# A state-space scan stage: who weighs the states, who normalizes, and where the logarithm's last steps run

## The edit

GpSimd weighs all 8 pairs, straight from the loaded rows of C; the copy of C to PSUM is gone, and its two PSUM banks become a second buffer for the products of enter. C has 4 slots, the states have a ring of 3. GpSimd evaluates 3 of the polynomial's later coefficients where it had 6, and VectorE 5 where it had 2; VectorE's steps are written to the PSUM bank that then takes dt x. From batch 3 on ScalarE normalizes, in two passes of four instructions (subtract the mean, then scale), one round ahead of where VectorE did it. On TensorE the preparation's products stand ahead of the pair's additions, and one of them a pair earlier.

```diff
...
+STATS_LINKS = 3 + RSQRT_LINKS
+
+
 def finish_stats(dve, link, k, batches):
...
          0.10543623566627502, -0.05637361481785774, 0.019542528316378593, -0.0031760570127516985)
-LOG_DVE = 2
+LOG_DVE = 5
 LOG_LINKS = 2 * (len(LOG1P) - 2 - LOG_DVE) + 1
...
         self.dve_stats, self.dve_pre, self.pool_log = sem("s_dve_stats"), sem("s_dve_pre"), sem("s_pool_log")
+        self.centred = sem("s_centred")
         self.act_passed, self.pool_passed = sem("s_act_passed"), sem("s_pool_passed")
...
+    def centre(self, act, b):
+        act.wait_ge(self.dve_stats, (1 if b < 4 else 2) * STATS_LINKS)
+        act.wait_ge(self.xT_done, b)
+        for c in range(TILES):
+            ins = act.activation(self.xn[:, c, :], self.k.x[:, b * TILES + c, :], ACT.Identity, bias=self.k.stats[:, b * TILES + c, 1:2])
+        ins.then_inc(self.centred, 1)
+
+    def spread(self, act, b):
+        act.wait_ge(self.centred, b - 2)
+        for c in range(TILES):
+            ins = act.activation(self.xn[:, c, :], self.xn[:, c, :], ACT.Copy, scale=self.k.rstd[:, b * TILES + c:b * TILES + c + 1])
+        ins.then_inc(self.xn_ready, 1)
+
     def stats(self, dve, batches):
...
         finish_stats(dve, chain.link, self.k, batches)
+        part = slice(batches[0] * TILES, (batches[-1] + 1) * TILES)
+        chain.link(dve.tensor_scalar(self.k.stats[:, part, 1], self.k.stats[:, part, 0], -1.0, None, ALU.mult))
         self.stats_chained += chain.n
...
+    def log_steps(self, dve, b, before=()):
+        dve.wait_ge(self.poly_ready, b + 1)
+        for s, n in before:
+            dve.wait_ge(s, n)
+        link = Chain(dve, self.dve_pre, b * LOG_DVE).link
+        for n, c in enumerate(LOG1P[LOG_DVE - 1::-1]):
+            link(dve.scalar_tensor_tensor(self.dtxb[:, :], self.dtxb[:, :] if n else self.pl[:, :], c, self.ee[:, :], ALU.add, ALU.mult))
+
     def step_length(self, dve, b):
-        dve.wait_ge(self.poly_ready, b + 1)
-        link = Chain(dve, self.dve_pre, b * LOG_DVE).link
-        for c in LOG1P[LOG_DVE - 1::-1]:
-            link(dve.scalar_tensor_tensor(self.pl[:, :], self.pl[:, :], c, self.ee[:, :], ALU.add, ALU.mult))
-        dve.scalar_tensor_tensor(self.dt[:, b % 2, :], self.zb[:, b % 2, :], 0.0, self.pl[:, :], ALU.max, ALU.add).then_inc(self.dt_ready, 1)
+        dve.scalar_tensor_tensor(self.dt[:, b % 2, :], self.zb[:, b % 2, :], 0.0, self.dtxb[:, :], ALU.max, ALU.add).then_inc(self.dt_ready, 1)
         dve.wait_ge(self.dt_ready, b + 1)
...
                 if ends(r, 1):
+                    front.log_steps(dve, 0)
                     front.step_length(dve, 0)
...
     PAIRS = N // 2
-    HALF = PAIRS // 2
+    C_RING = 4
+    C_USES = PAIRS // C_RING
+    HS_RING = 3
     with ExitStack() as ctx:
...
         nA, diag, hT, dt, dtxb = k.nA, front.diag, front.hT, front.dt, front.dtxb
-        brow, crow = sb("brow", [P, 2, 2, S]), sb("crow", [P, 2, 2, S])
+        brow, crow = sb("brow", [P, 2, 2, S]), sb("crow", [P, C_RING, 2, S])
         dA = sb("dA", [P, 2, 2, S])
...
         yb, postb = ps("yb"), front.pre2
-        cb, dBx = ps("cb", 2), ps("dBx", 2)
-        hs_even = k.gate_a0[:, :, :].rearrange("p b d -> p (b d)")
+        dBx = [ps(f"dBx{i}", 2) for i in range(2)]
+        states = [k.gate_a0[:, :, :].rearrange("p b d -> p (b d)"), flat(hs[:, 0, :, :]), flat(hs[:, 1, :, :])]
         zeroed = sem("s_zeroed")
-        b_loaded, c_loaded = [sem(f"b_loaded{s}") for s in range(2)], [sem(f"c_loaded{s}") for s in range(2)]
-        dA_ready, dBx_ready, scan_done, ch_ready, pool_ch_ready, y_acc, yg_ready, out_done, x_ready = (
-            sem("s_" + n) for n in ("dA_ready", "dBx_ready", "scan_done", "ch_ready", "pool_ch_ready", "y_acc", "yg_ready", "out_done", "x_ready"))
-        c_copied = sem("c_copied")
+        b_loaded, c_loaded = [sem(f"b_loaded{s}") for s in range(2)], [sem(f"c_loaded{s}") for s in range(C_RING)]
+        dA_ready, dBx_ready, scan_done, ch_ready, y_acc, yg_ready, out_done, x_ready = (
+            sem("s_" + n) for n in ("dA_ready", "dBx_ready", "scan_done", "ch_ready", "y_acc", "yg_ready", "out_done", "x_ready"))
         act_passed = front.act_passed
         block = ctx.enter_context(nc.Block())
-        CREDITS = {x_ready: 1, y_acc: 4, ch_ready: 1, pool_ch_ready: 2, dBx_ready: 2, scan_done: 2, c_copied: 1, yg_ready: 1}
+        CREDITS = {x_ready: 1, y_acc: 4, ch_ready: 2, dBx_ready: 2, scan_done: 2, yg_ready: 1}
+
+        def same_states(m):
+
+            return m - HS_RING if m >= HS_RING else max(n for n in range(PAIRS) if n % HS_RING == m) - PAIRS
+
         def rounds(eng, step):
-            for r0, r1 in ((0, 1), (1, 2), (2, 3), (3, 4), (4, B - 2), (B - 2, B - 1), (B - 1, B), (B, B + 1)):
+            for r0, r1 in ((0, 1), (1, 2), (2, 3), (3, 4), (4, 5), (5, 6), (B - 2, B - 1), (B - 1, B), (B, B + 1)):
                 on = dict(ahead=r0 + 2 < B, back=r0 < B - 1, main=r0 < B, post=r0 >= 1)
...
                 def load(tile, m, first, loaded):
-                    sp.dma_start(tile[:, m % 2, :, :].rearrange("p j s -> p (j s)"),
-                                 front.bc_dram[r, first + 2 * m:first + 2 * m + 2, :].rearrange("j s -> (j s)").partition_broadcast(P)).then_inc(loaded[m % 2], 16)
+                    slot = m % len(loaded)
+                    sp.dma_start(tile[:, slot, :, :].rearrange("p j s -> p (j s)"),
+                                 front.bc_dram[r, first + 2 * m:first + 2 * m + 2, :].rearrange("j s -> (j s)").partition_broadcast(P)).then_inc(loaded[slot], 16)
...
                     load(brow, m, 0, b_loaded)
-                    if post or m >= 2:
-                        if m % 2:
-                            sp.wait_ge(pool_ch_ready, r * HALF + m // 2 + 2)
-                        else:
-                            sp.wait_ge(c_copied, r * HALF + m // 2 + 1)
+                    if post or m >= C_RING:
+                        sp.wait_ge(ch_ready, r * PAIRS + m - C_RING + 1 + 2)
                     load(crow, m, N, c_loaded)
...
                 def weigh_states(m):
-                    i = m // 2
-                    pool.wait_ge(c_loaded[1], (r * HALF + i + 1) * 16)
-                    pool.wait_ge(scan_done, r * PAIRS + m + 1 + 2)
-                    pool.wait_ge(y_acc, r * PAIRS + m + 1)
-                    pool.tensor_tensor(flat(ch[:, m % 4, :, :]), flat(hs[:, i % 2, :, :]), flat(crow[:, 1, :, :]), ALU.mult).then_inc(pool_ch_ready, 1)
-
-                if back:
-                    front.log_start(pool, r + 1)
-                    poly_first(pool, front, chain)
-                    poly_more(pool, front, chain, LOG_MORE[0])
-                weigh_states(1)
-                if back:
-                    poly_more(pool, front, chain, *LOG_MORE[1:3])
-                weigh_states(3)
-                if back:
-                    poly_more(pool, front, chain, *LOG_MORE[3:5])
-                weigh_states(5)
-                if back:
-                    poly_more(pool, front, chain, *LOG_MORE[5:])
-                    poly_end(pool, front, chain)
-                weigh_states(7)
-                if back and post:
-                    split_weights(r - 1)
+                    q = r * PAIRS + m
+                    pool.wait_ge(c_loaded[m % C_RING], (r * C_USES + m // C_RING + 1) * 16)
+                    pool.wait_ge(scan_done, q + 1 + 2)
+                    pool.wait_ge(y_acc, q + 1)
+                    pool.tensor_tensor(flat(ch[:, m % 4, :, :]), states[m % HS_RING], flat(crow[:, m % C_RING, :, :]), ALU.mult).then_inc(ch_ready, 1)
+
+                for m in range(PAIRS):
+                    weigh_states(m)
+                    if back and m == 0:
+                        front.log_start(pool, r + 1)
+                        poly_first(pool, front, chain)
+                        poly_more(pool, front, chain, LOG_MORE[0])
+                    if back and m == 1:
+                        poly_more(pool, front, chain, LOG_MORE[1])
+                    if back and m == 2:
+                        poly_more(pool, front, chain, *LOG_MORE[2:])
+                        poly_end(pool, front, chain)
+                    if back and post and m == 6:
+                        split_weights(r - 1)
...
                 def add_pair(r, m):
-                    if m % 2:
-                        pe.wait_ge(pool_ch_ready, r * HALF + m // 2 + 1 + 2)
-                    else:
-                        pe.wait_ge(ch_ready, r * HALF + m // 2 + 1 + 1)
+                    pe.wait_ge(ch_ready, r * PAIRS + m + 1 + 2)
                     for j in range(2):
...
                 for m in range(PAIRS):
+                    if ahead and m == 1:
+                        front.turn(pe, b)
+                    if ahead and m == 2:
+                        pe.wait_ge(x_ready, r)
+                        front.conv(pe, b)
+                    if ahead and m == 3:
+                        front.bc_rows(pe, b)
+                    if ahead and m == 5:
```

(44 more changed lines are left out.)

## What the kernel has to compute

```python
h = _layernorm(x, axis=-1) * (1 + ca) + sa
u = silu(xp[:, :-2] * conv_w[0] + xp[:, 1:-1] * conv_w[1] + xp[:, 2:] * conv_w[2])
Bcoeff, Ccoeff = jnp.split(u @ W_bc + b_bc, 2, axis=-1)
A = -jnp.exp(A_log)
dt = jax.nn.softplus((u @ W_dt + b_dt) @ W_dtp + b_dtp)
# per channel d, state n, along tokens l:
#   hs[l] = exp(A * dt[l]) * hs[l-1] + B[l] * dt[l] * h[l];   y[l] = sum_n C[l] * hs[l]
y = _ssm_chunked_scan(h, A, Bcoeff, Ccoeff, dt)
x = x + ga * (y + h * Dcoeff)
```

## Baseline

| what | us |
|---|---|
| median of 3 runs | 1735.55 |
| the profiled execution, its own time | 1733.99 |
| its span in the profile | 1732.3 |
| VectorE busy in the span | 1250.2 (72%) |
| GpSimd busy in the span | 891.2 (51%) |
| ScalarE busy in the span | 1062.8 (61%) |
| first scan begins, last one begins | 993.4, 1317.7 |

### Profiler output for the unedited kernel

One profiled execution on the slowest core, in us unless ns is written; L12 is line 12 of the kernel. 1 busy time (PEld: TensorE's weight loads), 2 busy tenths in 40 slices (PEclk: granted clock), 3 DMA queues, 4 the chain that ended last, 5 costly groups with the idle time before them and its releaser, 6 DMA issues. The chain is left out here.

```text
span 1732.3 us, 29658 instructions
## 1 busy us (share of the span) xinstructions
PE 1317.6 (76%) x8526; PEld 586.9 (34%) x8589; DVE 1250.2 (72%) x2064; ACT 1062.8 (61%) x1633; POOL 891.2 (51%) x849
## 2 busy tenths in 40 slices
PE   4588788888888788874566456676655899999998
PEld 3233333333333333332233222222222444444444
DVE  4666767676776777873598598988897666667754
ACT  2276767676766576752654455555542787877776
POOL 3033535252524243422887455656551677777787
PEclk7589999999989899986787777777777999999999
DMA  5231313131312122100000166776562877777885
GB/s 133 73 111 42 113 34 111 39 98 43 96 54 86 56 77 72 48 11 1 1 0 2 53 212 212 230 227 209 198 219 104 186 194 178 184 190 185 183 188 139
DMA packets 123690, 198.73 MB, mean 115 GB/s; under 512 B 24604, under 2 KB 60088, under 8 KB 123576
## 3 DMA queue, kind: packets, MB, share of 16 engines
q1 hardware_dynamic: 122136, 195.08, 39.9%
q10 hardware_dynamic: 1440, 2.10, 0.4%
HBM read 167.76 MB, written 28.84 MB: 113 GB/s over the span
## 5 line engine op out<-in xcount | busy, mean ns | idle before, releaser
L959 DVE TENSOR_REDUCE bmax<-p1b 128x4 f32<-128x512 f32 x640 | 411.0, 686 | 139.0 <-PE p1b L704 134.2
L642 ACT ACTIVATE pT<-p2b 128x512 f32<-128x512 f32 x640 | 349.2, 602 | 192.4 <-PE p2b L756 191.3
L1925 POOL TENSOR_TENSOR hid_l<-e_hid,w_experts 128x1024 f16<-128x1024 f32 (+1 forms) x136 | 281.2, 2084 | 101.4 <-ACT w_experts L2068 100.6
L2184 DVE TENSOR_TENSOR e_hid<-ub,share 128x1024 f32<-128x1024 f32 x128 | 155.9, 1223 | 118.0 <-ACT ub L2079 100.6
L593 POOL CAST nsp<-qneg 128x16 bf16<-128x16 f32 x64 | 12.6, 198 | 441.5 <-DVE qneg L970 441.5
L1630 PE MATMUL yb<-ch,ident 128*128 128x512 f32 x256 | 159.1, 762 | 65.1 <-POOL ch L1592 52.3
L771 PE MATMUL ob<-pT,vs 128*32 128x512 f32 (+3 forms) x2048 | 192.3, 463 | 1.9 <-POOL pT L602 1.2
L756 PE MATMUL p2b<-qs,ks 50*128 50x512 bf16 (+3 forms) x1024 | 131.8, 316 | 56.6 <-ACT pT L642 44.8
L2068 ACT ACTIVATE w_experts<-e_hid 128x1024 f16<-128x1024 f32 (+1 forms) x136 | 139.4, 1025 | 42.0 <-DVE e_hid L2184 41.9
L2079 ACT ACTIVATE ub<-ub 128x1024 f32<-128x1024 f32 (+1 forms) x136 | 134.0, 985 | 39.8 <-PE ub L1980 38.0
L602 POOL TENSOR_SCALAR_AFFINE_SELECT pT<-pT 128x1280 f32<-128x1280 f32 (+2 forms) x192 | 145.0, 788 | 11.6 <-ACT pT L642 11.6
(11 more groups left out here) (256 smaller groups left out, 2518.6 us busy)
## 6 DMA issues: line engine op xcount, KB each, us to landing
share<-shares SPq DMA_DIRECT2D x256, 256.0 KB, 4.4
brow<-bc_rows SPq DMA_DIRECT2D x64, 512.0 KB, 5.4
crow<-bc_rows SPq DMA_DIRECT2D x64, 512.0 KB, 5.2
q_stacks<-parts SPq DMA_DIRECT2D x96, 128.0 KB
k_stacks<-parts SPq DMA_DIRECT2D x96, 128.0 KB
qs<-q_stacks SPq DMA_DIRECT2D x128, 96.0 KB, 2.3
ks<-k_stacks SPq DMA_DIRECT2D x128, 96.0 KB, 2.4
qs<-nparts SPq DMA_DIRECT2D x128, 4.0 KB
```

The costliest lines, as they stand in the source:

```text
L642: act.activation(pT[:, g2 % 2, stored(w), :], p2b[bank_of(g2, w)][:, :], ACT.Exp, scale=SCALE).then_inc(exp_done, 1)
L959: dve.tensor_reduce(to, bank, AX, ALU.max).then_inc(first_read, 1)
L1925: pool.tensor_tensor(flat(hid_l[:, rounded(p), 0:n, :]), flat(hid[:, place(p), 0:n, :]), flat(hid_h[:, rounded(p), 0:n, :]), ALU.subtract) ...
L2184: dve.tensor_tensor(h, u, flat(share[:, p % SHARES, :, :]), ALU.mult).then_inc(hid_ready, 1)
```

## Expected

VectorE was taken to bound the scan stage: 4.7 us a round leave it, about 1 us is given back, 3.5 us saved in about seven and a half rounds, 26 us. Predicted 1709 us, 1694 to 1726 in 8 cases of 10.

## Measured

Faster: a run takes 2.5% less time than it did.

| | median us | ratio to before, 95% interval |
|---|---|---|
| before, run beside it | 1737.19 | |
| changed kernel | 1694.36 | 0.975 [0.9734, 0.9765] |
| the changed kernel's profiled run, its own time | 1694.61 (span 1692.9) | |

The kernel got 42.8 us faster by the medians. The spans of the two profiles differ by 39.4 us (1732.3 and 1692.9), and all of it lies in the scan stage: from the start of the first scan to the start of the last it takes 1317.7 - 993.4 = 324.3 us before and 1277.8 - 992.9 = 284.9 us after, 39.4 us less.

A forecast was written before the change was run, and what follows sets the result against it.

The forecast's parts named there:

- VectorE bounds the stage: Scan stage: VectorE sets the pace, busy 36.96 us of each stretch of some 41.9 us; what leaves it shortens the round.
- 28.3 us a round at most: GpSimd in the scan stage: 22.73 us plus 9.41 of weighings less 3.83 of multiplies, so it stays below VectorE.
- the way to the other side: Scan stage: B's loads and GpSimd's late weighings cost 45 us against 35 saved, ending near 1745 us; slower: chance 0.06.
- The net work that leaves VectorE: VectorE's round: 4.84 us weighings and 1.96 normalizing out, 2.07 polynomial in; net 4.7 us, less in the last rounds.
- I give back about 1 us a round: Scan stage: B's loads and ScalarE's mid-round bunch of work return about 1 us, leaving 3.5 us saved a round.
- about even: ScalarE's round: four copies of C lost against eight short normalizing passes gained, claimed to balance roughly.
- The loads of B's rows as the new wait: Scan stage: B's loads take 5.4 us to land, against 7.8 us between on average, shorter where only scan and product alternate.

## Afterwards

### Why the saving was larger than predicted

The prediction was 1709 us, 26 us less than before, in a range of 1694 to 1726; measured were 1694.4 us, 42.8 us less by the medians. As a ratio to the kernel before, the forecast was 0.985 with 0.976 to 0.995 for the range, and measured was 0.975. The direction was right, the size was not.

**The main cause of the measured outcome**: VectorE set the pace of the scan stage. The 32 weighings there, products of the states with the rows of C, 38.7 us, left it. With them went ScalarE's 32 copies of C's rows, which had made ScalarE's decays, the exp(A dt) that each scan needs, late for the scans. The stage, from the start of the first scan to the start of the last, fell from 324.3 to 284.9 us, of which 20.4 us are less VectorE work and 19.0 us less VectorE idle time. With only ScalarE's copies put back into the changed kernel, the scans' waits for decays rose from 4.1 to 24.0 us, VectorE's idle time in the stage was back at 33.7 us (33.8 before the change, 14.8 after it), and the kernel went from 1694.4 to 1709.4 us. With only the early preparation put into the kernel before (the normalization done on ScalarE a round ahead, TensorE's preparation products first), weighings and copies staying, it took 1724.8 us.

Taken in this order the 39.4 us of the stage are 11.9 for the early preparation, 10.6 for the weighings' move together with the polynomial's, the second buffer and the longer rings, and 16.9 for the end of the copies; the medians give 11, 15 and 15. The shares depend on the order: with the normalization alone put back on VectorE in the changed kernel, it took 1713.1 us, 18.8 more.

**VectorE bounds the stage: right.** It was busy 292.8 of 326.6 us before and 272.4 of 287.2 us after. GpSimd was forecast at 28.3 us a round at most and came to 29.4 in full rounds. The forecast started from a mean of 22.7 us, which counts the short last round in, where full rounds had 25.3. It still didn't set the pace: the way to the other side that was named, late loads and late weighings holding the scan in every pair, didn't come; in the changed kernel's stage no wait of VectorE's names GpSimd. When the polynomial's old share was put back on GpSimd, VectorE waited 14.1 us for it and the kernel took 1704.7 us.

**The net work that leaves VectorE, 4.7 us a round, 35 us in all: too high.** It was 20.4 us. The polynomial steps that come in were sized at 0.69 us each, as they ran before, 14.5 us for the stage; they came to 23.2 us. The first step of each round reads two SBUF tiles while GpSimd weighs and took 1.89 us in the mean, and the product dt x, also with two SBUF operands, went from 0.70 to 1.04 us. With all five steps kept in SBUF the 35 steps took 52.0 us instead of 32.8 and the kernel 1707.6 us. Normalizing, too, left less than the 1.96 us a round taken for it: the group fell by 6.9 us, not by 9.8. That error alone would have made the forecast too optimistic.

**"I give back about 1 us a round" to late loads and late decays: this is the step that failed.** The sign was wrong. VectorE's idle time fell by 19.0 us, where the sum has it rise by 9 (35 less 26; the 1 us a round is 7.5, and 4.7 less 1 is 3.7, not the 3.5 that it goes on with). The error of 28 us on this side outweighed 14.6 us on the work's side. That the two partly cancelled is luck: with the work sized right and the same give-back the forecast would have been 11 us saved, further off.

Behind it stands a misreading of ScalarE: its four copies a round against eight normalizing passes were called "about even" and put at nothing. They weren't even in busy time (32.7 us of copies out, 12.6 us of passes in). More than that, the copies stood in ScalarE's program order ahead of decays, and 18 of the 32 had to wait there for a load of C's rows, 63.2 us in all. A group's busy time doesn't show that; its idle time ahead does. Whether the copies' work or their standing behind loads counted more was not separated.

**The loads of B's rows as the new wait: didn't come.** The forecast's fear was 5.4 us to land with less time for it. They landed in 4.3 us in the median, and from the first scan on VectorE waited for them 3.1 us instead of 4.9. What C's four slots have in this was not separated.

**What was not foreseen and brought little**: the second buffer for the products takes 0.24 us out of each bare pair of scan and product (3.74 to 3.50 us from scan to scan). With the old order of waiting put back the stage was 5.1 us longer and the kernel took 1696.1 us, 1.8 us more, which the noise doesn't separate from none.

### What to carry to other kernels

When a helper engine gives up a job, price not only the job but what that engine had to wait for ahead of it in its program order: everything queued behind comes earlier. Here the pacing engine's idle time fell by 19.0 us and its own work by 20.4. When work moves to GpSimd, look which VectorE instructions will then run beside it with two SBUF operands, and put one operand into PSUM where a bank is free for the time (13.2 us of this kernel). And after removing work from the pacing engine, read its idle time in the same stretch before adding "new waits": it may have been waiting for what you just removed.

### What the runs showed of the hardware that I had not expected

- A polynomial step on VectorE with two SBUF operands of 128x512 took 0.69 us in the median of the run with all steps in SBUF, 1.49 us in the mean and up to 3.22 us; with one operand in PSUM it took 0.70 us all 32 times. The Trainium skill has the rule on the page "SBUF — State Buffer", section "Who interferes with whom"; this case shows its price, 13.2 us of the kernel for the place of one operand in four steps a round.
- The 128x128 normalization on VectorE, one SBUF tile in, took longer beside GpSimd's work too. Four in a row took 1.11 us where GpSimd was idle; in the kernel before they took 0.50 us each in the mean, and 0.96 us in the run that put them back beside GpSimd's weighings. GpSimd's own split of the weights went from 2.86 to 3.15 us in the mean.
- TensorE's granted clock over the stage rose from 0.77 to 0.82 of full speed, means between its two levels (1.2 and 2.4 GHz), with up to 0.88 in one round, while its busy time there fell from 212.8 to 198.1 us. No wait of VectorE's in the changed kernel names TensorE, and TensorE's additions waited 56.7 us for GpSimd's weighed states.
